# Edge stage of a graph network: messages summed as three bf16 parts on bf16 one-hots, in place of f32 products

## The chip, the cores and the metric

One NeuronCore of a Trainium2 chip runs the whole program. The metric is the device time of one launch in microseconds (us). The engines are TensorE (PE; its weight loads are listed apart as PEld), VectorE (DVE), ScalarE (ACT), GpSimd (POOL) and SyncE (SP). A measured time is the median of some runs without a profile; the profile is one further execution.

## The reference, cut to what matters

A graph of 6250 nodes with 64 features and 200,000 directed edges goes through four layers, each followed by a residual and a layer norm. The change lies in the fourth:

```
pair_emb = concatenate([node_emb[src], node_emb[dst]], axis=-1)
h = relu(pair_emb @ W1 + b1)
interaction = h @ W2 + b2
gate = sigmoid(interaction @ Wg + bg)
gated = interaction * gate
summed = segment_sum(gated, src, num_segments=N)
counts = segment_sum(ones(src.shape[0]), src, num_segments=N)
pooled = summed / maximum(counts, 1.0)[:, None]
x = layernorm(x + pooled)
```

## The kernel before, in words

The first three layers take the span up to about 2146 us. They are not touched. The fourth layer then splits `pair_emb @ W1` in two products per node (one for a source, one for a destination), and what is left for an edge is to fetch two rows of 64 numbers, add them, and go on. This is the **edge stage**, up to about 4990 us.

Edges are sorted by source and cut into groups of 512 (`G` = 4 runs of `P` = 128 edges); there are 391 groups. A source tile is 128 nodes. A group whose edges touch two tiles is worked on twice, once for each, so there are `ITEMS` = 440 **items**. One item takes these steps, each on an engine of its own:

- POOL fetches the destination rows of a group with four indirect transfers (L1089), 128 rows each, into `BGT`, a ring of eight groups. Before it uses a slot again it waits on `b_copied`, that is on the copy of the group that lay there.
- SP loads the group's source numbers as rows (`SROW`, L1219).
- ACT `copy_part` copies the source tile's rows to `AT` (L1382) and the group's fetched rows to `BT` (L1387). The second copy waits until POOL has seen the group land.
- DVE `make_hot_t` builds `OT`, a bf16 one-hot with nodes on partitions (L918).
- PE `hidden`: three bf16 products of `AT` with `OT` (L1723) spread the source rows over 512 edges, and four f32 products of `BT` with an identity (L1726) add the destination rows. ACT `hidden` applies the relu to `H` (L1394).
- PE `interact`: four f32 products of `H` with `W2` and `W2 @ Wg` side by side (L1736). ACT `gate` makes the sigmoid `SG` (L1400).
- DVE `gated` multiplies the two to `MG` (L934), f32, 4 x 64 message columns and a column of ones for the count.
- DVE `make_hot` builds `OS`, four f32 one-hots with edges on partitions (L926).
- PE `sum_edges`: four f32 products of `OS` with `MG` into 65 columns (L1748), which add up the messages of a source. An f32 product is eight records in the trace for each four in the program (two passes).
- DVE `add_sum` adds these 65 columns to `total` in the column of the item's tile (L943).

The order on each engine is written out by hand in a loop of four items. PE does `hidden(i)`, `interact(i-1)`, `sum_edges(i-2)`. DVE does `make_hot_t(i)`, `gated(i-2)`, `add_sum(i-3)`, `make_hot(i)`. ACT does `hidden(i)`, `copy_part(i+2)`, `gate(i-1)`. Between the engines stand semaphores: `sum_edges(i)` waits for `gated_ready` and `os_ready`; `interact(i)` waits for `h_ready`; `hidden(i)` waits for `ot_ready`, `at_ready` and `b_copied`.

Of the kernel before, what the change touches and what calls it, by code (L numbers as in the profile page):

```python
# [9 lines left out]
F32 = mybir.dt.float32  # L10
BF16 = mybir.dt.bfloat16
# [4 lines left out]
P = 128  # L16
NODES = 6250
EDGES = 200000
D = 64
# [64 lines left out]
G = 4  # L84
# [53 lines left out]
def build_gnn(nc, x_in, src_in, dst_in, w0, b0, u1, v1, w2l, b2l, w1, b1, w2, b2, wg, bg, out):  # L138
# [11 lines left out]
    with ExitStack() as ctx:  # L150
# [3 lines left out]
        def sem(name):  # L154
            return ctx.enter_context(nc.semaphore(name))
# [4 lines left out]
        iota_f = sb("iota_f", [P, P], F32)  # L160
        iota_b = sb("iota_b", [P, P], BF16)
# [122 lines left out]
        src_items = stage_f[:, 0:ITEMS_PAD * G]  # L284
# [18 lines left out]
        AT = ring(4, 3 * D, BF16)  # L303
        SROW = ring(4, G * P, BF16)
        OT = ring(2, G * P, BF16)
        OS = ring(4, G * P, F32).rearrange("p s (j n) -> p s j n", j=G)
        SG = ring(2, G * D, F32).rearrange("p s (j f) -> p s j f", j=G)
        MG = ring(2, G * (D + 1), F32).rearrange("p s (j f) -> p s j f", j=G)
        H = ring(2, G * P, F32)
        gidx = sb("gidx", [P, SPAN * G], I32)  # L310

        ps = ctx.enter_context(nc.psum_tensor("ps", [P, 8, 512], F32))
# [86 lines left out]
        os_ready = sem("os_ready")  # L399
# [3 lines left out]
        gate_ready = sem("gate_ready")  # L403
        gated_ready = sem("gated_ready")
        sum_ready = sem("sum_ready")
        sum_taken = sem("sum_taken")
        stored_out = sem("stored_out")

# [41 lines left out]
        def _(e):  # L450
            q = Seq(e, dve)
# [66 lines left out]
            for n, s in enumerate(plan):  # L518
# [8 lines left out]
                for half in range(halves):  # L527
# [54 lines left out]
            for k in range(WB):  # L582
                n = min(P, WINDOWS - k * P)
# [313 lines left out]
            b_rows(EG - 1)  # L897


            q.done(e.memset(MG[:, :, :, D:D + 1], 1.0))  # L900
            q.done(e.memset(H[D:D + 1, :, :], 1.0))
            for g in range(EG):
                t0, t1 = group_tiles(g)
# [9 lines left out]
            def make_hot_t(i, rnd, s, first):  # L913

                e.wait_ge(srow_landed[s], 16 * rnd + 16)
                if not first:
                    e.wait_ge(h_ps_ready, i - 1)
                e.tensor_scalar(OT[:, s % 2, :], SROW[:, s, :], part_f[:, 0:1], None,  # L918
                                ALU.is_equal).then_inc(ot_ready, 1)

            def make_hot(i, s, first):

                if not first:
                    e.wait_ge(sum_ready, i - 3)
                for j in range(G):
                    ins = e.tensor_scalar(OS[:, s, j, :], iota_f[:], src_items[:, bass.ds(G * i + j, 1)],  # L926
                                          None, ALU.is_equal)
                ins.then_inc(os_ready, 1)

            def gated(i, u, first):  # L930
                e.wait_ge(gate_ready, i + 1)
                if not first:
                    e.wait_ge(sum_ready, i - 1)
                e.tensor_tensor(MG[:, u, :, 0:D], SG[:, u, :, :],  # L934
                                ps[:, 2 + u, :].rearrange("p (j f) -> p j f", j=G)[:, :, 0:D],
                                ALU.mult).then_inc(gated_ready, 1)

            def add_sum(i, u):
                tile_reg = e.snap(e.value_load(tile_tab[0:1, bass.ds(i, 1)], min_val=0, max_val=NTP - 1))
# [8 lines left out]
            for i in range(4):  # L948
                make_hot_t(i, 0, i, i < 2)
                if i >= 2:  # L950
                    gated(i - 2, i % 2, i < 4)
                if i >= 3:
                    add_sum(i - 3, (i - 3) % 2)
                make_hot(i, i, True)
            with e.Fori(1, ITEMS // 4) as r:
                for s in range(4):
                    i = 4 * r + s
                    make_hot_t(i, r, s, False)
                    gated(i - 2, s % 2, False)
                    add_sum(i - 3, (s + 1) % 2)  # L960
                    make_hot(i, s, False)
            for i in (ITEMS - 2, ITEMS - 1):
                gated(i, i % 2, False)
            for i in range(ITEMS - 3, ITEMS):
                add_sum(i, i % 2)
            e.wait_ge(sum_taken, ITEMS + 1)
# [456 lines left out]
        def _(e):  # L1423
# [51 lines left out]
            for m in range(COLS // P):  # L1475
                ins = e.transpose(turn_ps[:, m * P:(m + 1) * P], keys[last % 2][:, m * P:(m + 1) * P], ident[:])
# [263 lines left out]
            def sum_edges(i, s, first):  # L1740

                u = s % 2
                e.wait_ge(gated_ready, i + 1)
                e.wait_ge(os_ready, i + 1)
                if not first:
                    e.wait_ge(sum_taken, i)
                for j in range(G):
                    ins = e.matmul(ps[:, 4 + u, 0:D + 1], OS[:, s, j, :], MG[:, u, j, :], start=(j == 0),  # L1748
                                   stop=(j == G - 1))
                ins.then_inc(sum_ready, 1)  # L1750

            e.wait_ge(dve, mark["a_split"])
# [38 lines left out]
```

## Time and profile before

| what | us |
|---|---|
| median of three runs (4983.54 to 5002.84) | 4994.31 |
| profiled execution, its own time | 5026.81 |
| its span, first to last instruction | 5025.0 |
| edge stage inside the span | 2146.4 to 4990 |
| mean granted TensorE clock over the span | 0.78 |

The granted clock is given as a share of 2.4 GHz: 1.00 is 2.4 GHz and 0.50 is 1.2 GHz, the two levels it has. An engine's busy time counts its instructions, not its waits. "Idle before" is time in which an engine waited ahead of a group of instructions, with the instruction that ended the wait. "Remote" names a release whose sender the trace does not show, and "issue" a wait that the profile has no other cause for.

### The profile page before, as it was taken

What the parts mean: (1) busy time and instruction counts of PE and PEld (TensorE: products, weight loads), DVE (VectorE), ACT (ScalarE), POOL (GpSimd) and SP (SyncE); (2) the same over time, 40 slices, a digit from 0 to 9 for tenths busy, and PEclk for the clock granted to TensorE, in tenths of its full rate; (3) what the DMA queues carried; (4) which work ended last, traced back from release to release, by engine and by line L of the source; (5) the groups of instructions that cost most, each with busy time, mean ns of one, the idle gap of its engine ahead of it and who ended that gap; (6) DMA issues with size and microseconds to landing.
All of it is one profiled execution on the core that took longest, in us unless ns stands there. A gap on an engine that the chain in (4) does not pass through costs nothing.

```text
span 5025.0 us, 126573 instructions
## 1 busy us (share of the span) xinstructions
PE 4097.2 (82%) x39351; PEld 3195.6 (64%) x39352; DVE 2184.7 (43%) x6634; ACT 1762.8 (35%) x3890; POOL 1588.3 (32%) x1694
## 2 busy tenths in 40 slices
PE   6872688888798989857888978888778898889896
PEld 3441344444598989846766767777667676677675
DVE  9998899999502111322222222222222222222224
ACT  7861688888300000222222222222222222222221
POOL 0000100000000000155555555555555555555552
PEclk9985899999899999957776676666776667766665
DMA  1000122222698888611111111111111111111211
GB/s 39 4 2 9 73 102 105 112 102 102 248 328 304 313 299 310 210 35 39 40 40 39 40 38 39 38 39 38 38 40 39 38 39 38 39 40 39 40 40 24
DMA packets 182862, 444.87 MB, mean 89 GB/s; under 512 B 52923, under 2 KB 111555, under 8 KB 156959
## 3 DMA queue, kind: packets, MB, share of 16 engines
q1 hardware_dynamic: 131503, 387.98, 22.7%
q0 software_dynamic: 51040, 53.55, 5.6%
q8 instruction: 105, 1.72, 0.1%
q10 hardware_dynamic: 144, 1.05, 0.1%
q14 instruction: 70, 0.57, 0.0%
HBM read 356.29 MB, written 86.12 MB: 88 GB/s over the span
## 4 chain that ended last, share of the span: by engine, by line
PE 53%; DVE 13%; issue 11%; another core or an unknown queue 11%; ACTq 6%; ACT 4%; DMA 1%; DVEq 1%; POOL 0%; SPq 0%; PEldq 0%; POOLq 0%
PE ps L1576 13%; PE ps L1726 9%; PE ps L1748 8%; PE ps L1736 8%; DVE x L558 7%; PE ps L1723 7%; PE ps L1550 6%; DVE rows L712 3%; ACTq L1385 2%; ACTq L1379 2%; ACTq L1384 2%; ACT stage L1306 1%; PE ps L1469 1%; ACT x L1400 1%
## 5 line engine op out<-in xcount | busy, mean ns | idle before, releaser
L1089 POOL DMA_INDIRECT x<-b_table,gidx x1568 | 1487.9, 949 | 1300.8 <-ACT x L1387 797.4
L934 DVE TENSOR_TENSOR x<-x,ps 128x256 f32<-128x256 f32 x440 | 185.3, 421 | 1640.8 <-ACT x L1400 1429.8
L1394 ACT ACTIVATE x<-ps,b1col 64x512 f32<-64x512 f32 x440 | 299.0, 680 | 1545.7 <-remote 792.5
L1736 PE MATMUL ps<-w2cat,x 65*128 65x128 f32 x3520 | 711.1, 360 | 102.9 <-ACT x L1394 68.0
L1726 PEld LDWEIGHTS ps<-ident,x 128*64 128x64 f32 x3520 | 621.3, 192 | 221.4 <-issue 189.5
L1748 PE MATMUL ps<-x 128*128 128x65 f32 x3520 | 653.9, 348 | 125.9 <-DVE x L934 106.0
L1736 PEld LDWEIGHTS ps<-w2cat,x 65*128 65x128 f32 x3520 | 600.4, 256 | 226.2 <-issue 156.1
L1726 PE MATMUL ps<-ident,x 128*64 128x128 f32 x3520 | 699.0, 360 | 54.5 <-issue 54.1
L1550 PE MATMUL ps<-rows 128*128 128x448 bf16 x2272 | 616.4, 400 | 147.9 <-DVE rows L712 69.6
L1748 PEld LDWEIGHTS ps<-x 128*128 128x128 f32 x3520 | 631.6, 268 | 152.1 <-DVE x L934 131.4
L1723 PE MATMUL ps<-x 128*64 128x512 bf16 x1320 | 540.4, 536 | 167.1 <-issue 117.7
L1550 PEld LDWEIGHTS ps<-rows 128*128 128x128 bf16 x2272 | 329.0, 145 | 435.2 <-issue 309.4
L712 DVE TENSOR_SCALAR rows<-iota_c,x 128x448 bf16<-128x448 bf16 x2272 | 577.2, 327 | 27.8 <-PE ps L1550 26.4
L1576 PE MATMUL ps<-x,rows 128*128 (+1 forms) x13230 | 413.7, 194 | 57.5 <-issue 39.0
L1576 PEld LDWEIGHTS ps<-x,rows 128*128 128x128 bf16 x13230 | 402.8, 99 | 68.3 <-issue 63.3
L1306 ACT ACTIVATE stage<-ps 128x448 bf16<-128x448 f32 x700 | 387.3, 557 | 117.5 <-PE ps L1550 108.3
L558 DVE TENSOR_TENSOR x<-x 128x512 f32<-128x512 f32 (+5 forms) x570 | 394.4, 750 | 16.8 <-ACT x L1267 11.4
L1290 ACT ACTIVATE ps<-zero_col 128x448 f32<-128x448 f32 x707 | 395.2, 569 | 0.0
L926 DVE TENSOR_SCALAR x<-iota_f,stage 128x128 f32<-128x128 f32 x1760 | 393.3, 299 | 0.1
L1387 ACT ACTIVATE x<-x 128x256 f32 x442 | 184.1, 416 | 436.0 <-issue 377.0
L1723 PEld LDWEIGHTS ps<-x 128*64 128x64 bf16 x1320 | 138.6, 135 | 301.9 <-issue 233.7
L1576 PE MATMUL ps<-x 128*128 (+1 forms) x8820 | 275.0, 194 | 19.1 <-issue 18.9
(271 smaller groups left out, 2610.7 us busy)
## 6 DMA issues: line engine op xcount, KB each, us to landing
rows<-adjacency SPq DMA_DIRECT2D x90, 1024.0 KB, 5.7
adjacency<-stage SPq DMA_DIRECT2D x50, 1568.0 KB, 5.2
x<-adjacency SPq DMA_DIRECT2D x60, 1024.0 KB, 5.8
x<-src_rows SPq DMA_DIRECT2D x440, 128.0 KB
rows<-adjacency SPq DMA_DIRECT2D x90, 544.0 KB, 4.9
x<-adjacency SPq DMA_DIRECT2D x60, 544.0 KB, 5.3
x<-b_table,gidx POOLq DMA_INDIRECT x1568
key_rows<-x ACTq DMA_DIRECT2D x1, 1024.0 KB, 4.3
```

The costliest lines, as they stand in the source:

```text
L558: ins = e.tensor_tensor(view(b, high, down), view(a, 0, down), view(a, 1, down), op)
L712: ins = e.tensor_scalar(hot_dst[:, k, :], iota_c[:], rel_col[:, bass.ds(i0 + k, 1)], None, ALU.is_equal)
L926: ins = e.tensor_scalar(OS[:, s, j, :], iota_f[:], src_items[:, bass.ds(G * i + j, 1)], None, ALU.is_equal)
L1089: e.indirect_dma_start(out=BGT[:, s, j, :], out_offset=None, in_=b_table, in_offset=bass.IndirectOffsetOnAxis(ap=gidx[:, u * G + j:u * G + ...
L1290: e.activation(ps[:, bank, 0:WIN], repeat(zero_col[:], WIN), ACT.Copy).then_inc(evicted, 1)
L1306: e.activation(stage[:, h, v * WIN:(v + 1) * WIN], ps[:, v % RINGW, 0:WIN], ACT.Copy).then_inc(strip_out, 1)
L1550: e.matmul(psf[:, bass.ds(at_bank, WIN)], hot_src[:, k // HOTS, :, k % HOTS], hot_dst[:, k % HOTS, :], start=False, stop=False, skip_group ...
L1576: ins = e.matmul(acc_ps[:, t, :], tile_rows[n][:, c:c + P], x3[:, bass.ds(r * SLOTS + ((layer + 1) % 2 * NTP + n), 1), k * D:(k + 1) * D]. ...
L1723: e.matmul(ps[0:D, u, :], AT[:, s, k * D:(k + 1) * D], OT[:, u, :], start=(k == 0), stop=False, skip_group_check=True)
L1726: ins = e.matmul(ps[0:D, u, j * P:(j + 1) * P], BT[:, s, j * D:(j + 1) * D], ident[:], start=False, stop=(j == G - 1), skip_group_check=True)
L1736: ins = e.matmul(ps[:, 2 + u, j * P:(j + 1) * P], H[0:D + 1, u, j * P:(j + 1) * P], w2cat[:], start=True, stop=True)
L1748: ins = e.matmul(ps[:, 4 + u, 0:D + 1], OS[:, s, j, :], MG[:, u, j, :], start=(j == 0), stop=(j == G - 1))
```

## The change

`OS` becomes bf16 (0 and 1 are exact there) and is made from `iota_b`. The f32 messages `MG` are split by DVE into three bf16 parts `MP`: the first is `MG` cast to bf16, then the first part is taken off `MG` in f32, the rest is cast to the second part, and what is left after that is written as the third. So DVE does five instructions where it did one multiplication, and each of the four that are new waits for the one ahead of it. The four one-hots of the next item stand between them, and no longer behind `add_sum`. `sum_edges` does twelve bf16 products, three for each run of 128 edges, into the same 65 columns, and waits on `msg_parts` (the third part) in place of `gated_ready` (the multiplication). ACT's `gate` and PE's `interact` still wait on `gated_ready`.

```
-        OS = ring(4, G * P, F32).rearrange("p s (j n) -> p s j n", j=G)
+        OS = ring(4, G * P, BF16).rearrange("p s (j n) -> p s j n", j=G)
...
-        MG = ring(2, G * (D + 1), F32).rearrange("p s (j f) -> p s j f", j=G)
+        MG = ring(2, G * D, F32).rearrange("p s (j f) -> p s j f", j=G)
+        MP = ring(2, 3 * G * (D + 1), BF16).rearrange("p s (k j f) -> p s k j f", k=3, j=G)
...
+            def hot(i, s, j):
+                return e.tensor_scalar(OS[:, s, j, :], iota_b[:], src_items[:, bass.ds(G * i + j, 1)], None,
+                                       ALU.is_equal)
...
-            def gated(i, u, first):
+            def gated_parts(i, u, first, i_hot, s_hot, first_hot):
                 e.wait_ge(gate_ready, i + 1)
                 if not first:
                     e.wait_ge(sum_ready, i - 1)
-                e.tensor_tensor(MG[:, u, :, 0:D], SG[:, u, :, :],
-                                ps[:, 2 + u, :].rearrange("p (j f) -> p j f", j=G)[:, :, 0:D],
+                v, parts = MG[:, u, :, :], MP[:, u, :, :, 0:D]
+                e.tensor_tensor(v, SG[:, u, :, :], ps[:, 2 + u, :].rearrange("p (j f) -> p j f", j=G)[:, :, 0:D],
                                 ALU.mult).then_inc(gated_ready, 1)
+                if not first_hot:
+                    e.wait_ge(sum_ready, i_hot - 3)
+                hot(i_hot, s_hot, 0)
+                e.wait_ge(gated_ready, i + 1)
+                e.tensor_copy(parts[:, 0, :, :], v).then_inc(msg_split, 1)
+                hot(i_hot, s_hot, 1)
+                e.wait_ge(msg_split, 3 * i + 1)
+                e.tensor_tensor(v, v, parts[:, 0, :, :], ALU.subtract).then_inc(msg_split, 1)
+                hot(i_hot, s_hot, 2)
+                e.wait_ge(msg_split, 3 * i + 2)
+                e.tensor_copy(parts[:, 1, :, :], v).then_inc(msg_split, 1)
+                hot(i_hot, s_hot, 3).then_inc(os_ready, 1)
+                e.wait_ge(msg_split, 3 * i + 3)
+                e.tensor_tensor(parts[:, 2, :, :], v, parts[:, 1, :, :], ALU.subtract).then_inc(msg_parts, 1)
...
                     make_hot_t(i, r, s, False)
-                    gated(i - 2, s % 2, False)
+                    gated_parts(i - 2, s % 2, False, i, s, False)
                     add_sum(i - 3, (s + 1) % 2)
-                    make_hot(i, s, False)
...
-                e.wait_ge(gated_ready, i + 1)
+                e.wait_ge(msg_parts, i + 1)
                 e.wait_ge(os_ready, i + 1)
...
                 for j in range(G):
-                    ins = e.matmul(ps[:, 4 + u, 0:D + 1], OS[:, s, j, :], MG[:, u, j, :], start=(j == 0),
-                                   stop=(j == G - 1))
+                    for k in range(3):
+                        w = D if k else D + 1
+                        ins = e.matmul(ps[:, 4 + u, 0:w], OS[:, s, j, :], MP[:, u, k, j, 0:w],
+                                       start=(j == 0 and k == 0), stop=(j == G - 1 and k == 2), skip_group_check=True)
```

VectorE, the last of the four items in the loop of the edge stage, before. L918 is the one-hot `OT`, L934 the multiplication, L943 `add_sum`, L926 the first of the four one-hots `OS`.

```order
L918 TENSOR_SCALAR x<-x,part_f 128x512 [waits h_ps_ready,srow_landed3]
L934 TENSOR_TENSOR x<-x,ps 128x4x64 [waits sum_ready,gate_ready]
...
L943 ISA [waits sum_taken,sum_ready]
L943 TENSOR_TENSOR stage<-stage,ps 128x65
L926 ISA [waits sum_ready]
L926 TENSOR_SCALAR x<-iota_f,stage 128x128
```

The same item after the change. L921 is `OT`, L941 the multiplication, L925 a one-hot `OS`, L947 and L953 the casts, L950 and L956 the subtractions, L979 `add_sum`.

```order
L921 TENSOR_SCALAR x<-x,part_f 128x512 [waits h_ps_ready,srow_landed3]
L941 TENSOR_TENSOR x<-x,ps 128x256 [waits sum_ready,gate_ready]
L925 ISA [waits sum_ready]
L925 TENSOR_SCALAR x<-iota_b,stage 128x128
L947 CAST x<-x 128x4x64 [waits gated_ready]
...
L950 TENSOR_TENSOR x<-x 128x256 [waits msg_split]
...
L953 CAST x<-x 128x4x64 [waits msg_split]
...
L956 TENSOR_TENSOR x<-x 128x4x64 [waits msg_split]
...
L979 ISA [waits sum_taken,sum_ready]
L979 TENSOR_TENSOR stage<-stage,ps 128x65
```

The one-hots have moved from behind `add_sum` to between the five steps on the message, and `add_sum` is now the last of the item.

TensorE, one item of the loop before, from `interact` (L1736) over `sum_edges` (L1748) to the next `hidden` (L1723):

```order
L1736 MATMUL ps<-w2cat,x 128x128 [waits gated_ready,h_ready]
L1736 MATMUL ps<-w2cat,x 128x128 x3
L1748 MATMUL ps<-x 128x65 [waits sum_taken,os_ready,gated_ready]
L1748 MATMUL ps<-x 128x65 x3
L1717 REGISTER_ALU
L1723 MATMUL ps<-x 64x512 [waits b_copied,h_ready,ot_ready,at_ready]
```

After the change `interact` is L1772, `sum_edges` L1786 and `hidden` L1759:

```order
L1772 MATMUL ps<-w2cat,x 128x128 [waits gated_ready,h_ready]
L1772 MATMUL ps<-w2cat,x 128x128 x3
L1786 MATMUL ps<-x 128x65 [waits sum_taken,os_ready,msg_parts]
L1786 MATMUL ps<-x 128x64 x2
L1786 MATMUL ps<-x 128x65
...
L1759 MATMUL ps<-x 64x512 [waits b_copied,h_ready,ot_ready,at_ready]
```

Four instructions have become twelve (the pattern of one of 65 and two of 64 columns four times over), and the wait names `msg_parts`. Nothing else on TensorE has moved.

## Rows read from the trace of the kernel before

**Rows 1.** The page's first line.

```profile
span 5025.0 us, 126573 instructions
```

**Rows 2.** Window: us, busy us (records) of PE, PEld, DVE, ACT, POOL; clock, DMA, GB/s.

```profile
2146.40:4990.00 2843.60, 2409.86 (x11880) 1958.73 (x11880) 773.16 (x3074) 752.94 (x1764) 1475.94 (x1565) 0.67 0.18 38
```

**Rows 3.** Windows of 7 us: first and last full at clock 0.50.

```profile
2192.00:2199.00 7.00, 7.00 (x29) 5.68 (x28) 1.03 (x5) 1.01 (x2) 4.62 (x5) 0.50 0.24 62
...
4978.00:4985.00 7.00, 7.00 (x34) 6.67 (x33) 0.42 (x1) 1.73 (x4) 0.00 (x0) 0.50 0.00 0
```

**Rows 4.** Timeline of PE from 2857: start, us, engine, line, operation, count.

```profile
2857.28 1.49 PE L1723 MATMUL ps<-x 128*64 128x512 bf16 x3
...
2862.28 1.81 PE L1748 MATMUL ps<-x 128*128 128x65 f32 x8
2864.01 1.49 PE L1723 MATMUL ps<-x 128*64 128x512 bf16 x3
```

**Rows 5.** Timeline of POOL in the same stretch; in brackets the idle time before.

```profile
2863.84 0.94 POOL L1089 DMA_INDIRECT x<-b_table,gidx  x1 [1.94 <-ACT x L1387]
...
2870.51 0.94 POOL L1089 DMA_INDIRECT x<-b_table,gidx  x1 [1.97 <-ACT x L1387]
```

**Rows 6.** Timeline of DVE in the same stretch.

```profile
2863.37 0.42 DVE L934 TENSOR_TENSOR x<-x,ps 128x256 f32<-128x256 f32 x1 [4.32 <-ACT x L1400]
...
2864.47 0.89 DVE L926 TENSOR_SCALAR x<-iota_f,stage 128x128 f32<-128x128 f32 x4
```

**Rows 7.** Windows: bf16 products of 64 columns (L1576) at either clock.

```profile
1316.10:1319.30 3.20, 3.20 (x58) 3.15 (x59) 2.88 (x7) 0.00 (x0) 0.00 (x0) 0.50 1.00 422
1350.00:1400.00 50.00, 49.60 (x1657) 48.88 (x1653) 0.00 (x0) 0.00 (x0) 0.00 (x0) 1.00 0.99 366
```

**Rows 8.** Groups of DVE by form: count, busy us, mean ns, idle before.

```profile
L558 DVE TENSOR_TENSOR x<-x 128x256 f32<-128x256 f32 x48 | 16.6, 420 | 0.2
L755 DVE CAST x<-AGG 128x512 bf16<-128x512 f32 x18 | 7.7, 427 | 0.6
L755 DVE CAST x<-AGG 128x128 bf16<-128x128 f32 x3 | 0.7, 227 | 0.1
```

**Rows 9.** Waits of the edge stage: waiter, releaser, us in total, times, longest.

```profile
POOL x L1089 <- ACT x L1387: 797.4, 200, 10.9
ACT x L1394 <- remote: 792.5, 114, 10.9
...
PE ps L1748 <- DVE x L934: 106.0, 93, 5.8
```

**Rows 10.** Timeline of all engines, 3363 to 3389, cut to one stall.

```profile
3368.12 0.94 POOL L1089 DMA_INDIRECT x<-b_table,gidx  x1 [5.01 <-ACT x L1387]
...
3369.31 1.00 PE L1748 MATMUL ps<-x 128*128 128x65 f32 x8
...
3371.04 1.04 PE L1726 MATMUL ps<-ident,x 128*64 128x128 f32 x8
...
3375.36 0.23 DVE L943 TENSOR_TENSOR stage<-stage,ps 128x65 f32 x1 [3.56 <-PE ps L1748]
...
3376.86 0.94 POOL L1089 DMA_INDIRECT x<-b_table,gidx  x1 [0.30 <-issue]
...
3379.66 0.68 ACT L1394 ACTIVATE x<-ps,b1col 64x512 f32<-64x512 f32 x1 [8.40 <-remote]
...
3382.43 0.42 DVE L934 TENSOR_TENSOR x<-x,ps 128x256 f32<-128x256 f32 x1 [5.69 <-ACT x L1400]
...
3382.91 0.94 POOL L1089 DMA_INDIRECT x<-b_table,gidx  x1 [5.10 <-ACT x L1387]
3382.91 1.97 PE L1748 MATMUL ps<-x 128*128 128x65 f32 x8 [0.32 <-DVE x L934]
```

**Rows 11.** Chain that ended last, within the edge stage, by line.

```profile
by line: another core or an unknown queue 19.0%; PE ps L1726 15.2%; PE ps L1748 13.8%; PE ps L1736 13.6%; PE ps L1723 12.4%; issue 11.7%; ACTq L1385 3.1%; ACTq L1379 3.0%; ACTq L1384 2.8%; ACT x L1400 1.5%; DVE x L934 0.9%; ACT x L1394 0.6%
```

**Rows 12.** Groups by form, edge stage.

```profile
L1089 POOL DMA_INDIRECT x<-b_table,gidx x1552 | 1472.6, 949 | 1296.1 <-ACT x L1387 797.4 <-issue 489.6 <-DMA x<-b_table,gidx 9.1
```

More of the change, by code:

```diff
@@ L405, in build_gnn @@
         sum_ready = sem("sum_ready")
+        msg_split = sem("msg_split")
+        msg_parts = sem("msg_parts")
         sum_taken = sem("sum_taken")
@@ L897, in _ @@
             b_rows(EG - 1)
-            q.done(e.memset(MG[:, :, :, D:D + 1], 1.0))
+            q.done(e.memset(MP[:, :, 0, :, D:D + 1], 1.0))
             q.done(e.memset(H[D:D + 1, :, :], 1.0))
@@ L925, in make_hot @@
                 for j in range(G):
-                    ins = e.tensor_scalar(OS[:, s, j, :], iota_f[:], src_items[:, bass.ds(G * i + j, 1)],
-                                          None, ALU.is_equal)
+                    ins = hot(i, s, j)
                 ins.then_inc(os_ready, 1)
-            def gated(i, u, first):
+            def gated_parts(i, u, first, i_hot, s_hot, first_hot):
                 e.wait_ge(gate_ready, i + 1)
@@ L933, in gated, with last_parts @@
                     e.wait_ge(sum_ready, i - 1)
-                e.tensor_tensor(MG[:, u, :, 0:D], SG[:, u, :, :],
-                                ps[:, 2 + u, :].rearrange("p (j f) -> p j f", j=G)[:, :, 0:D],
+                v, parts = MG[:, u, :, :], MP[:, u, :, :, 0:D]
+                e.tensor_tensor(v, SG[:, u, :, :], ps[:, 2 + u, :].rearrange("p (j f) -> p j f", j=G)[:, :, 0:D],
                                 ALU.mult).then_inc(gated_ready, 1)
+                if not first_hot:
[12 more added lines that the diff above has]
+                e.tensor_tensor(parts[:, 2, :, :], v, parts[:, 1, :, :], ALU.subtract).then_inc(msg_parts, 1)
+            def last_parts(i, u):
+                e.wait_ge(gate_ready, i + 1)
+                e.wait_ge(sum_ready, i - 1)
+                v, parts = MG[:, u, :, :], MP[:, u, :, :, 0:D]
+                e.tensor_tensor(v, SG[:, u, :, :], ps[:, 2 + u, :].rearrange("p (j f) -> p j f", j=G)[:, :, 0:D],
+                                ALU.mult).then_inc(gated_ready, 1)
+                e.wait_ge(gated_ready, i + 1)
+                e.tensor_copy(parts[:, 0, :, :], v).then_inc(msg_split, 1)
+                e.wait_ge(msg_split, 3 * i + 1)
+                e.tensor_tensor(v, v, parts[:, 0, :, :], ALU.subtract).then_inc(msg_split, 1)
+                e.wait_ge(msg_split, 3 * i + 2)
+                e.tensor_copy(parts[:, 1, :, :], v).then_inc(msg_split, 1)
+                e.wait_ge(msg_split, 3 * i + 3)
+                e.tensor_tensor(parts[:, 2, :, :], v, parts[:, 1, :, :], ALU.subtract).then_inc(msg_parts, 1)
             def add_sum(i, u):
@@ L950, in _ @@
                 if i >= 2:
-                    gated(i - 2, i % 2, i < 4)
+                    gated_parts(i - 2, i % 2, i < 4, i, i, True)
+                else:
+                    make_hot(i, i, True)
                 if i >= 3:
                     add_sum(i - 3, (i - 3) % 2)
-                make_hot(i, i, True)
             with e.Fori(1, ITEMS // 4) as r:
@@ L958, in _ @@
                     make_hot_t(i, r, s, False)
-                    gated(i - 2, s % 2, False)
+                    gated_parts(i - 2, s % 2, False, i, s, False)
                     add_sum(i - 3, (s + 1) % 2)
-                    make_hot(i, s, False)
             for i in (ITEMS - 2, ITEMS - 1):
-                gated(i, i % 2, False)
+                last_parts(i, i % 2)
             for i in range(ITEMS - 3, ITEMS):
```

## The prediction

> **What bounds the kernel now.** I read the page first, for the span [rows 1] and for where the edge stage lies, then that stage in one window. There TensorE is busy for 2409.86 of 2843.60 us, GpSimd for 1476, VectorE for 773 and ScalarE for 753, at a mean granted clock of 0.67 [rows 2]. 2843.60 us over 440 items are 6.46 us an item. No engine is busy all the time, so the mean hides that the stage has two ways of running. I then read it in steps of 7 us, about one item each.
>
> In 123 of the 406 windows of 7 us between 2150 and 4992, TensorE is busy for all of the 7 us at clock 0.50, which is 1.2 GHz; the first and the last are shown [rows 3]. That is 861 us in which nothing but TensorE counts. Its timeline there [rows 4] repeats every 2864.01 - 2857.28 = 6.73 us; of these the sum of the messages (L1748) takes 2864.01 - 2862.28 = 1.73 us. So 861 / 6.73 = 128 items run like that. In the same stretch GpSimd waits about 1.95 us ahead of each group of four gathers, for the copy of an older group by ScalarE [rows 5]; a group takes 2870.51 - 2863.84 = 6.67 us, of which the gathers and what lies between them are 6.67 - 1.97 = 4.70 us.
>
> The other 312 items share 2843.6 - 861 = 1983 us, 6.35 us each, and a faster clock does not help them much. The timeline around 3370 shows why [rows 10]. GpSimd issues eight gathers in one run, from 3368.12 to 3377.80. Meanwhile TensorE starts a sum at 3369.31 that lasts 1.00 us, yet VectorE sees it done at 3375.36, and ScalarE sees the identity products (started at 3371.04, 1.04 us long) at 3379.66, 1.9 us behind the end of the run. Only then can ScalarE copy a group, and GpSimd starts again at 3382.91. ScalarE's relu has 114 waits of this kind, 792.5 us in all, and their releaser is not in the trace [rows 9]. I call it a late completion and do not know its cause. The cycle from one run to the next, 3382.91 - 3368.12 = 14.79 us for two groups in this instance, is made of the gathers, the delay behind them and one pass through ScalarE. How long TensorE's own products take is not in it.
>
> **The sum on TensorE.** Eight f32 records fall away, twelve bf16 ones come. The nearest row for a bf16 product of 64 columns with its own weights is that of the second layer (L1576): 58 in 3.20 us at clock 0.50, 55 ns each, and 1657 in 49.60 us at clock 1.00, 30 ns each [rows 7]. Twelve are 0.66 us or 0.36 us. At clock 0.50 the sum gets shorter by 1.73 - 0.66 = 1.07 us; at 1.00 by at most 1.00 - 0.36 = 0.64 us. Where TensorE is all that counts this is 128 x 1.07 = **-137 us**. GpSimd allows it: an item of 6.73 - 1.07 = 5.66 us is still more than the 4.70 us of the gathers, but its pause shrinks to about 0.9 us. The bounds of this term are the two rivals below, in which those items gain less or all items gain.
>
> **The split on VectorE.** The trace has no cast of 256 elements; it has one of 512 (427 ns) and one of 128 (227 ns) [rows 8], so about 0.29 us, between these bounds. A subtraction is taken as the f32 one of 256 elements, 420 ns [rows 8]. The four new steps are 2 x 0.29 + 2 x 0.42 = 1.42 us an item. That is 440 x 1.42 = 625 us more on an engine that is busy for 773 of 2844 us, so what hides it is VectorE's own idle time; the last multiplication before waited 4.32 us for its sigmoid [rows 6]. It can't become the bound: 773 + 625 is half of the stage.
>
> What counts is the chain. Before, the sum could start when the multiplication was done. Now it waits for four more steps in a row, and four one-hots stand between them. These took 0.89 us as f32 [rows 6]. So the third part comes 1.42 us later if the one-hots are free, 1.42 + 0.89 = 2.31 us later if they keep their price. I take 2.0: bf16 one-hots write half the bytes, but the waits from step to step keep them from overlapping. In the steady stretch this costs nothing. The multiplication there ends at 2863.79 and the sum of that item starts one round later, at 2862.28 + 6.73 = 2869.01 [rows 4, 6], 5.2 us behind; with 1.07 us off the round and 2.0 us on the chain, 2.2 us are left. It costs where TensorE already waits for the multiplication: 93 times, 106 us [rows 9], mostly behind a late completion, as at 3382.91 [rows 10]. There the sum starts up to 2.0 us later and is 1.07 us shorter: 93 x 0.93 = 86 us if it all lies on the path, nothing if GpSimd's cycle hides it. At 3382.91 GpSimd has already been restarted when the sum starts, and goes its own way; the identity products of the second group's item come behind the sum. I take half, **+43 us**.
>
> **The moved one-hots.** They leave the place between `add_sum` and the next `OT`, so `OT` follows `add_sum` at once, 0.9 us earlier than before when `add_sum` is the late one. `add_sum` itself now stands behind the third part: up to 2.0 us later. What is queued behind it is the `OT` of the next item, which TensorE's next `hidden` waits for. Where the sigmoid came last, `OT` moves by 2.0 - 0.9 = +1.1 us; where `add_sum` did, by -0.9 us. In the steady stretch `add_sum` waits for the sum anyway, and `OT` is made a full item ahead. I put this at nothing, with the 0.9 us of slack in that order as its cover; if the cover were gone, it would be part of the +86 us above, since the same sum and the same stalled places are meant.
>
> **The rest.** The weight of the gathers, ScalarE's work and SP's loads don't change. The late completions are taken as unchanged.
>
> **Sum.** 5026.8 (the profiled execution) - 137 + 43 = 4932.8. That execution is 5026.8 - 4994.3 = 32.5 us over the median, so **4900 us**, 1.9% less.
>
> **Rivals.** What a measurement of this kernel can tell from no change is about 0.5%, 25 us.
>
> First, the steady stretches turn into the other kind. Their pause on GpSimd falls from 1.95 to 0.9 us, and late completions stand beside gathers without a long pause [rows 10]. Then the 128 items gain 6.73 - 6.35 = 0.38 us, 49 us in all, and the split's +43 takes it back: 4994 - 49 + 43 = 4988. For it: nothing in the trace shows TensorE-bound items with such a short pause. Against: part of the shorter sum would remain in the others.
>
> Second, slower: the late completions get longer. TensorE gets 31 records an item in place of 27 (4 more for the sum, 3, 8 and 8 stay); if completions are held back while gathers are issued, more records are held back, and all pairs of groups run like the 14.79 us of [rows 10]. 391 / 2 x 14.79 = 2891 us against 2844, +48 us, so 5042; with half of the split's wait in each pair (196 x 0.46 = 90 us) 5132. It decides from the point where the mean pair takes over 14.5 us (2844 / 196). For it: 19.0% of the chain is such unexplained time [rows 11]. Against: the shorter sum leaves more room for the same number of releases.
>
> Third, relief everywhere. The sum's line has 13.8% of the chain of the stage [rows 11], 392 us; if it all shrinks from 1.73 to 0.66, 392 x 0.62 = 243 us go, and nothing comes back: 4751. Against: the chain puts time on TensorE that GpSimd's cycle would take up.
>
> Fourth, GpSimd is held up. Each of the two casts of an item could keep it from preparing a gather, 2 x 0.29 x 391 = 227 us if GpSimd were always on the path. It waits for ScalarE for 797.4 us in the stage [rows 9], so I take half, 114 us: 4900 + 114 = 5014. Against: the gathers' mean is 949 ns over the stage beside 773 us of VectorE's work, and 0.94 us in a steady row [rows 5, 12]. The Trainium skill, "SBUF - State Buffer", section "SBUF: two separate sides", speaks for it: VectorE and GpSimd share a pair of ports, taken for a whole instruction, and a copy of f32 inside SBUF in VectorE's two-port mode keeps GpSimd from writing the descriptors of its transfers. No row here shows such a copy beside a gather, since the casts that the trace has lie in other stages.
>
> **How the numbers follow.** My forecast 0.38, the first rival 0.18, slower by late completions 0.24, relief everywhere 0.12, GpSimd held up 0.08. Its own range is 4850 (nothing of the split on the path: 4857) to 4950 (all of it: 4943). The range for 8 in 10 reaches from the third rival, 4740, to the second's end, 5130. Faster is the forecast and the third rival, 0.50; within 0.5% the first and half of what GpSimd's hold would give, 0.20; slower the rest, 0.30.
>
> **What would show it.** Right: steady items of about 5.7 us with a sum of 0.66 us at clock 0.50; the relu's late releases about as many as 114; TensorE's wait on the third part up from 106 us by at most 190; gathers at 0.95 us. Wrong: no steady stretch left (first rival); longer waits with an unseen releaser, or pairs of groups over 14.5 us (second); gathers clearly over 0.95 us (fourth); the 6.35 us items shortened (third). What would upset it most is the late completion, whose cause I don't know: if it depends on what TensorE issues, everything outside the 128 items moves.

## The result, and the profile after

The changed kernel takes 5186.75 us (median of eight runs, 5183.13 to 5194.51) where the kernel before takes 4997.08 us: 1.0384 of it, 95% interval 1.0367 to 1.0401. It is slower by 190 us, and outside the range that I gave. One of the eight runs of the kernel before took 5839.14 us, in a slower state, and the ratio goes by the others. The profiled execution has a span of 5195.0 us where it was 5025.0 [rows 1].

All of it lies in the edge stage, whose window grows from 2843.6 [rows 2] to 3013.6 us, 6.85 us an item. The columns are those of rows 2:

```profile
2146.40:5160.00 3013.60, 2110.93 (x13640) 1585.07 (x13640) 1179.39 (x4837) 741.50 (x1765) 1503.63 (x1565) 0.69 0.16 36
```

TensorE is busy for 2111 us in place of 2410, with 13,640 records in place of 11,880. So it has lost 299 us of work and the stage is 170 us longer. The clock is not what costs this: its mean over the stage rose from 0.67 to 0.69. The stretches in which nothing but TensorE counted are gone. Of the windows of 7 us that are full at clock 0.50 there were 123 [rows 3]; 11 of 430 are left, of which these are the first and the last:

```profile
2654.00:2661.00 7.00, 7.00 (x37) 5.63 (x36) 3.50 (x16) 1.73 (x4) 3.37 (x4) 0.50 0.25 56
...
4985.00:4992.00 7.00, 7.00 (x37) 5.57 (x36) 3.21 (x15) 1.73 (x4) 3.42 (x4) 0.50 0.23 52
```

Where the time is now is in the waits. The relu is L1430 now, ScalarE's copy L1423, the gathers L1125, the third part L956 and the sum L1786; the lines answer to [rows 9]:

```profile
ACT x L1430 <- remote: 1459.4, 168, 11.2
...
POOL x L1125 <- ACT x L1423: 1031.2, 215, 10.3
...
PE ps L1786 <- DVE x L956: 318.5, 179, 6.4
```

The relu's releases by a sender that the trace does not show were 114 with 792.5 us and are 168 with 1459.4 us. GpSimd's wait for ScalarE's copy went from 797 to 1031 us. In the chain that ended last, the unknown releaser takes 34.8% of the stage where it had 19.0% [rows 11], and the sum's line 3.2% where it had 13.8%:

```profile
by line: another core or an unknown queue 34.8%; issue 17.8%; PE ps L1762 8.1%; PE ps L1759 6.9%; ACTq L1421 4.6%; ACTq L1415 4.2%; ACTq L1420 4.1%; PE ps L1772 4.0%; PE ps L1786 3.2%; DVE x L925 2.5%; ACT x L1436 2.3%; DVE x L956 1.3%; ACT
```

One cycle of the changed kernel, from one run of eight gathers to the next, shows both what the sum has gained and what the cycle makes of it:

```profile
3370.37 0.42 DVE L941 TENSOR_TENSOR x<-x,ps 128x256 f32<-128x256 f32 x1 [3.73 <-ACT x L1436]
...
3370.85 0.94 POOL L1125 DMA_INDIRECT x<-b_table,gidx  x1 [4.77 <-ACT x L1423]
...
3372.12 0.43 DVE L956 TENSOR_TENSOR x<-x 128x256 bf16<-128x256 f32 x1
...
3372.61 0.83 PE L1786 MATMUL ps<-x 128*128 128x65 bf16 x12 [0.44 <-DVE x L956]
...
3375.72 1.91 PE L1762 MATMUL ps<-ident,x 128*64 128x128 f32 x8
...
3379.81 0.98 POOL L1125 DMA_INDIRECT x<-b_table,gidx  x1 [0.30 <-issue]
...
3380.08 0.38 PE L1759 MATMUL ps<-x 128*64 128x512 bf16 x1 [0.59 <-issue]
...
3380.80 0.39 PE L1759 MATMUL ps<-x 128*64 128x512 bf16 x1 [0.34 <-issue]
...
3382.21 0.58 PE L1759 MATMUL ps<-x 128*64 128x512 bf16 x1 [1.03 <-issue]
...
3382.43 0.68 ACT L1430 ACTIVATE x<-ps,b1col 64x512 f32<-64x512 f32 x1 [9.40 <-remote]
...
3387.93 0.94 POOL L1125 DMA_INDIRECT x<-b_table,gidx  x1 [7.14 <-ACT x L1423]
```

The twelve records of the sum take 0.83 us at the slow clock (eight took 1.81 [rows 4]). Yet the identity products that start at 3375.72 and are 1.91 us long are seen by the relu at 3382.43, 1.64 us behind the end of the last gather, and GpSimd starts again at 3387.93: 17.1 us for this pair of groups, 3013.6 / 195.5 = 15.4 us on average, where it was 2843.6 / 195.5 = 14.5.

TensorE itself stops as well. The three products of L1759 above belong to one group, and the program has no wait between them; still 0.34 and 1.03 us pass idle. Pauses of over 0.3 us inside such a group come to 120 (90 us in all) in the kernel before and to 360 (325 us) here. In 108 and 315 of them TensorE had begun 45 to 55 records since the first gather of the run.

### The profile page after: what moved, and what is told of

Its sections match the earlier page's. It is cut to its first block, busy times and chain, and to the rows that moved or that the text cites. A ratio compares the mean times of both kernels' runs of the same rounds, so it can differ in the third digit from the quotient of the medians.

```text
span 5195.0 us, 133052 instructions
## 1 busy us (share of the span) xinstructions
PE 3802.9 (73%) x41111; PEld 2827.5 (54%) x41112; DVE 2591.1 (50%) x8394; ACT 1750.0 (34%) x3890; POOL 1615.5 (31%) x1694
## 4 chain that ended last, share of the span: by engine, by line
PE 34%; another core or an unknown queue 20%; DVE 16%; issue 15%; ACTq 9%; ACT 4%; DVEq 1%; DMA 1%; POOL 0%; SPq 0%; PEldq 0%; POOLq 0%
PE ps L1612 13%; DVE x L561 7%; PE ps L1586 6%; PE ps L1762 5%; PE ps L1759 4%; DVE rows L715 4%; ACTq L1421 3%; ACTq L1415 2%; ACTq L1420 2%; PE ps L1772 2%; PE ps L1786 2%; DVE x L925 1%; ACT x L1436 1%; ACT stage L1342 1%
## 5 line engine op out<-in xcount | busy, mean ns | idle before, releaser
L1125 POOL DMA_INDIRECT x<-b_table,gidx x1568 | 1515.6, 967 | 1466.0 <-ACT x L1423 1031.2
L1430 ACT ACTIVATE x<-ps,b1col 64x512 f32<-64x512 f32 x440 | 298.5, 679 | 1796.7 <-remote 1459.4
L1762 PEld LDWEIGHTS ps<-ident,x 128*64 128x64 f32 x3520 | 640.6, 197 | 323.5 <-issue 299.1
L1762 PE MATMUL ps<-ident,x 128*64 128x128 f32 x3520 | 730.1, 367 | 118.1 <-issue 116.9
L941 DVE TENSOR_TENSOR x<-x,ps 128x256 f32<-128x256 f32 x438 | 183.5, 419 | 1246.4 <-ACT x L1436 1182.7
L1759 PE MATMUL ps<-x 128*64 128x512 bf16 x1320 | 554.8, 539 | 242.9 <-issue 174.1
L1786 PE MATMUL ps<-x 128*128 128x64 bf16 (+1 forms) x5280 | 329.8, 216 | 533.0 <-DVE x L956 318.5
L1772 PE MATMUL ps<-w2cat,x 65*128 65x128 f32 x3520 | 655.4, 342 | 24.0 <-ACT x L1430 14.3
L1772 PEld LDWEIGHTS ps<-w2cat,x 65*128 65x128 f32 x3520 | 555.7, 240 | 139.7 <-issue 110.7
L1786 PEld LDWEIGHTS ps<-x 128*128 128x128 bf16 x5280 | 271.5, 112 | 585.9 <-DVE x L956 360.6
L925 DVE TENSOR_SCALAR x<-iota_b,stage 128x128 bf16<-128x128 bf16 x1760 | 450.6, 256 | 0.0
L979 DVE TENSOR_TENSOR stage<-stage,ps 128x65 f32 x440 | 98.0, 223 | 534.7 <-remote 301.6
L1759 PEld LDWEIGHTS ps<-x 128*64 128x64 bf16 x1320 | 138.9, 134 | 394.9 <-issue 353.1
L1423 ACT ACTIVATE x<-x 128x256 f32 x442 | 184.0, 416 | 427.1 <-issue 345.9
```

The lines of the kernel that those rows point to most:

```text
L925: return e.tensor_scalar(OS[:, s, j, :], iota_b[:], src_items[:, bass.ds(G * i + j, 1)], None, ALU.is_equal)
L1125: e.indirect_dma_start(out=BGT[:, s, j, :], out_offset=None, in_=b_table, in_offset=bass.IndirectOffsetOnAxis(ap=gidx[:, u * G + j:u * G + ...
L1759: e.matmul(ps[0:D, u, :], AT[:, s, k * D:(k + 1) * D], OT[:, u, :], start=(k == 0), stop=False, skip_group_check=True)
L1762: ins = e.matmul(ps[0:D, u, j * P:(j + 1) * P], BT[:, s, j * D:(j + 1) * D], ident[:], start=False, stop=(j == G - 1), skip_group_check=True)
L1772: ins = e.matmul(ps[:, 2 + u, j * P:(j + 1) * P], H[0:D + 1, u, j * P:(j + 1) * P], w2cat[:], start=True, stop=True)
L1786: ins = e.matmul(ps[:, 4 + u, 0:w], OS[:, s, j, :], MP[:, u, k, j, 0:w], start=(j == 0 and k == 0), stop=(j == G - 1 and k == 2), skip_gro ...
```

## The experiments

Four theories were to be told apart: **R**, completions are held while GpSimd gathers once some number of TensorE records has been issued, so 31 records an item hurt; **C**, the chain from the multiplication to the third part hurts; **V**, VectorE's added work as such hurts, beside GpSimd; **P**, the sum being short hurts, since it takes GpSimd's pauses away. Each ratio is to the kernel before in the same series on the same chip. There were four series, each on another chip, in which the kernel before took 5006, 5085, 5004 and 4987 us.

**One bf16 part.**

```
-                e.tensor_tensor(v, SG[:, u, :, :], ps[:, 2 + u, :].rearrange("p (j f) -> p j f", j=G)[:, :, 0:D],
+                e.tensor_tensor(parts[:, 0, :, :], SG[:, u, :, :], ps[:, 2 + u, :].rearrange("p (j f) -> p j f", j=G)[:, :, 0:D],
                                 ALU.mult).then_inc(gated_ready, 1)
...
-                e.tensor_copy(parts[:, 0, :, :], v).then_inc(msg_split, 1)
...
-                    for k in range(3):
+                    for k in range(1):
```

> Messages summed as one bf16 part only (the two lower parts are left out): four bf16 products an item, VectorE writes the product straight to bf16, no split; 23 TensorE records an item. Theory R (late completions go by the number of records that TensorE issues while GpSimd gathers): well below the kernel before, under 4850 us, and ScalarE's late releases by an unseen sender under 790 us. Theory C (the third part comes 2 us later and that is what the stalled cycles lose): also under 4950 us. Theory P (the shorter sum alone takes GpSimd's pauses away, which brings the late completions): about 5150 us or more.

Measured: 1.0039 (1.0017 to 1.0061), 5023.06 us. None of the theories had this. TensorE has 4 records less an item than the kernel before and, at the slow clock, over 1 us less work; VectorE has as many instructions; and the time stays. So the shorter sum gains nothing here even with fewer records, and theory P, which had 5150 us, is out as the cause of the whole loss. Why fewer records gained nothing isn't separated: GpSimd's runs without a pause of 0.6 us got longer at the same time, 45 of twelve gathers where the kernel before has 2. The trace shows a completion held over a run of twelve gathers, of which these are the first and the last:

```profile
2888.47 0.94 POOL L1108 DMA_INDIRECT x<-b_table,gidx  x1 [4.67 <-ACT x L1406]
...
2891.94 1.91 PE L1745 MATMUL ps<-ident,x 128*64 128x128 f32 x8
...
2893.78 2.08 PE L1755 MATMUL ps<-w2cat,x 65*128 65x128 f32 x8
2893.97 0.68 ACT L1413 ACTIVATE x<-ps,b1col 64x512 f32<-64x512 f32 x1 [3.69 <-issue]
...
2902.29 0.94 POOL L1108 DMA_INDIRECT x<-b_table,gidx  x1 [0.30 <-issue]
2905.52 0.38 ACT L1419 ACTIVATE x<-ps 128x256 f32<-128x256 f32 x1 [9.08 <-remote]
```

The relu at 2893.97 saw its products (2891.94, 1.91 us long) at once, behind 4 + 3 + 8 = 15 records issued since the run began. The next completion, that of the eight products at 2893.78 (records 16 to 23), was due at 2895.86 and seen at 2905.52, 2.3 us behind the last gather.

**Twelve products without a split.**

```
+            q.done(e.memset(MP[:, :, 1:3, :, :], 0.0))
...
-                e.tensor_copy(parts[:, 0, :, :], v).then_inc(msg_split, 1)
...
-                e.tensor_tensor(parts[:, 2, :, :], v, parts[:, 1, :, :], ALU.subtract).then_inc(msg_parts, 1)
```

> Twelve bf16 products as in the change, but the second and third part are zeros written once, and VectorE does no split (the lower parts are left out): 31 TensorE records, VectorE with seven instructions an item as before. Theory R: about 5150 to 5190 us, like the change. Theory C: under 4950 us. Theory P: about 5150 to 5190 us. VectorE's own extra work as the cause (theory V): about 4950 us.

Measured: 1.0159 (1.0142 to 1.0176), 5090.19 us. Eight records more than in the run above, the same VectorE: +1.2%. Theories C and V don't reach this, R does in sign, and it explains less than half of the change.

**The split alone.**

```
-                e.wait_ge(msg_parts, i + 1)
+                e.wait_ge(gated_ready, i + 1)
...
+                    ins = e.matmul(ps[:, 4 + u, 0:D + 1], OS[:, s, j, :], MG[:, u, j, :], start=(j == 0), stop=(j == G - 1))
```

> The split and the moved one-hots on VectorE as in the change, its parts unused; TensorE sums f32 products on f32 one-hots as before and waits for the multiplication alone. Theory R: as before, 4985 to 5020 us. Theory C: as before, since nothing waits for the third part but VectorE's own queue, at most 5040 us. Theory V: about 5150 us or more. Theory P: as before.

Measured: 1.0122 (1.0106 to 1.0139), 5065.33 us. All four missed: R, P and C said no change, V said as much as the whole. VectorE's work costs 1.2% though TensorE waits for none of it directly. GpSimd's gathers show a cost, 1002 ns each where they took 949, which is 81 us more busy time than in [rows 12] in a kernel that takes 60 us longer:

```profile
L1127 POOL DMA_INDIRECT x<-b_table,gidx x1551 | 1553.8, 1002 | 1258.4 <-ACT x L1425 819.7 <-issue 420.1 <-DMA x<-b_table,gidx 18.6
```

VectorE's order puts the next `OT` and `add_sum` behind the split too. How much of the 1.2% comes that way isn't told apart.

**One gather of four.**

```
-                for j in range(G):
+                for j in range(G - 1, G):
```

> The changed kernel with one gather of 128 rows for each group in place of four (three quarters of the fetched rows are left out). All theories that lay the late completions to the gathers: they go away, the releases by an unseen sender fall under 300 us, and the stage runs at what TensorE and the split need, 3.6 to 5.7 us an item, 4000 to 4700 us in all. If the late completions stay (over 1000 us of such waits), the gathers are not their cause.

Measured: 0.8288 (0.8274 to 0.8302), 4147.97 us, and no wait in the stage is left whose releaser is unseen. The gathers are what holds the completions, and the changed sum, with TensorE's 31 records, runs at (4147.97 - 2146) / 440 = 4.5 us an item beside them when they are few.

**Eight records more in the kernel before.**

```
+                for j in range(8):
+                    e.matmul(ps[0:D, 6, j:j + 1], AT[:, s, 0:D], OT[:, u, 0:1], start=True, stop=True, skip_group_check=True)
```

> The kernel before with eight more bf16 products of one column an item on TensorE, into a bank that nothing reads, between the source and the identity products: 35 records an item in place of 27, VectorE untouched, the f32 sum untouched. By the rows of 64 columns (55 ns at clock 0.50) they add at most 0.44 us of TensorE time an item. Theory R (a budget of some 16 to 20 records while GpSimd gathers, behind which completions are held): more held completions, late releases by an unseen sender from about 790 to over 1000 us, 5070 to 5250 us. Rival theory P (the bf16 sum hurts only because it is shorter and takes GpSimd's pauses away): only the steady stretches get longer, 128 items by 0.44 us, 5050 us, and held completions at most as many as before.

Measured: 1.0375 (1.034 to 1.0409), 5282.35 us, 197 us more. That is theory R's 70 to 250 us; P's 50 us is too little. TensorE's own longer items can't be all of it: 177 windows of 7 us are full at clock 0.50, which is 177 x 7 / (6.73 + 0.44) = 173 items, and at 0.44 us they make at most 76 us.

```profile
ACT x L1394 <- remote: 1176.2, 143, 17.1
...
DVE stage L943 <- remote: 408.4, 102, 6.5
```

On this chip the kernel with the one-hots moved (the next run) takes as long as the kernel before, and has

```profile
ACT x L1394 <- remote: 1020.0, 137, 11.9
...
DVE stage L943 <- remote: 166.9, 45, 10.7
```

So the late releases grow by 156 us at the relu and by 242 us at `add_sum`, with VectorE and the f32 sum untouched. TensorE's pauses inside a group go from 113 (106 us) to 346 (331 us).

**The one-hots moved.**

```
+                    make_hot(i, s, False)
                     add_sum(i - 3, (s + 1) % 2)
-                    make_hot(i, s, False)
```

> The kernel before with one edit of the change alone: the four f32 one-hots stand ahead of the addition of the sum and no longer behind it. Expected by the prediction: nothing, within 0.5% of the kernel before. Rival: the addition comes up to 0.9 us later and the next one-hot of the nodes 0.9 us earlier, which the stalled cycles feel: 30 to 60 us either way.

Measured: 0.9998 (0.9972 to 1.0024). The move costs nothing.

**A pause on GpSimd.**

```
+                for k in range(4):
+                    e.memset(idle[:, k, :], 0.0).then_inc(idle_done, 1)
                 again, first = not first, first and u < RING
```

> The kernel before with four small writes on GpSimd (about 1.9 us) ahead of each group of four gathers, so that eight gathers never follow each other without a pause. Theory: completions are held while GpSimd gathers and are let go about 1.7 us behind the last gather, so with a pause behind each group almost none is held across groups. Then GpSimd needs 6.9 us a group, 2700 us, and TensorE at 1.2 GHz 6.73 us an item, 2961 us: 4990 to 5110 us, no better than before, with late releases under 300 us. Rival: holding does not go by the runs of gathers, and the time grows by 391 x 1.9 us = 743 us where GpSimd is on the path: 5300 us or more.

Measured: 0.9478 (0.9447 to 0.951), 4825.85 us. Better than expected: the relu's late releases are down to 15 with 42.4 us, and TensorE, which I had taken at 1.2 GHz throughout, was granted 0.71 of 2.4 GHz in the stage.

> The changed kernel with the same pause on GpSimd ahead of each group. Theory (holding goes by the runs of gathers, and the shorter sum counts once it is gone): at 1.2 GHz 5.66 us an item, 2490 us, under GpSimd's 2700 us, so 4850 to 4950 us. Theory R adds: 26 records would fall into a run of four gathers, more than 16 to 20, so some are still held to 1.7 us behind each run, 5000 to 5100 us. Rival: as the changed kernel or worse, over 5190 us.

Measured: 0.963 (0.9599 to 0.9662), 4901.2 us. The change with a pause beats the kernel before, and the kernel before with a pause beats both. The relu has 26 late releases with 77.6 us, and the change still costs 1.5 points. What theory R added here (5000 to 5100 us, with the 26 records that fall into a run of four gathers) missed.

**The chain cut.**

```
-                v, parts = MG[:, u, :, :], MP[:, u, :, :, 0:D]
+                v, parts = MG[:, u, :, :], MZ[:]
...
-                e.wait_ge(msg_parts, i + 1)
+                e.wait_ge(gated_ready, i + 1)
```

> All of the change's work with its chain cut: VectorE multiplies and splits as in the change, into buffers that nothing reads, and TensorE sums twelve bf16 products of a constant, waiting for the multiplication alone (the messages are left out of the sum). Compared with the change (1.038 of the kernel before), what is missing is only TensorE's wait for the third part. Records (1.016) and VectorE's work beside the gathers (1.012) added up give 1.028; if they account for all but the chain, 1.025 to 1.031. If the chain is worth nothing, 1.036 to 1.040. If the chain is most of it, 1.02 or less.

Measured: 1.0315 (1.0286 to 1.0344), 5154.4 us, just over the band of 1.025 to 1.031. Records and VectorE's work nearly add up to it (1.59% + 1.22% = 2.8%); the wait for the third part is what is left to 1.0384, 0.7%, with about 0.3% of uncertainty.

**Four wide products.**

```
-                    for k in range(3):
-                        w = D if k else D + 1
-                        ins = e.matmul(ps[:, 4 + u, 0:w], OS[:, s, j, :], MP[:, u, k, j, 0:w], ...)
+                    ins = e.matmul(ps[:, 4 + u, 0:3 * (D + 1)], OS[:, s, j, :], MP[:, u, :, j, :].rearrange("p k f -> p (k f)"), ...)
```

> The changed kernel, complete, with four bf16 products of 195 columns an item (the three parts side by side) in place of twelve, so 23 records in place of 31; VectorE folds the three sums with one more reduction of 195 elements and then adds. Theory R: 1.004 (the one-part kernel with 23 records) + 0.012 for VectorE's work + about 0.01 for the chain = 1.02 to 1.03 of the kernel before, clearly below the change's 1.038. Rival (records don't matter, the split does): 1.035 to 1.05, since VectorE has still more to do.

Measured: 1.0107 (1.007 to 1.0144), 5065.16 us. The whole computation of the change with 23 records in place of 31, and more work on VectorE, takes away 2.8 of the 3.8%. It even lies below R's band; the rival is out. TensorE has no pause inside a group here.

**Shorter pauses in the kernel before**, of two writes, and then of three in the same place.

```
-                for k in range(4):
+                for k in range(2):
```

> The kernel before with two small writes on GpSimd ahead of each group (about 0.95 us) in place of four. If completions come free only 1.7 us behind the last gather, this pause is too short and some are held again: 0.96 to 0.99 of the kernel before, with over 100 late completions. If any gap frees them, GpSimd needs 0.95 us less a group, 391 x 0.95 = 371 us, and TensorE becomes the bound: 0.90 to 0.93.

> The kernel before with three small writes (about 1.4 us). Between the two: if 1.7 us are needed with what GpSimd does anyway between groups, 0.93 to 0.95; if completions are held again, 0.95 to 0.98.

Measured: 0.9856 (0.9826 to 0.9886) with two, 0.9285 (0.9263 to 0.9307) with three, 4646.22 us, a little under its band. Between these two the holding sets in again:

```profile
ACT x L1402 <- remote: 731.2, 135, 9.7
```

with two (135 late releases), and

```profile
ACT x L1402 <- remote: 44.8, 15, 3.3
```

with three (15). GpSimd's timeline with two and then with three shows the pauses themselves:

```profile
3000.56 0.95 POOL L1097 DMA_INDIRECT x<-b_table,gidx  x1 [0.30 <-issue]
3001.50 0.87 POOL L1078 MEMSET idle<- 1x448 bf16 x2
3002.53 0.95 POOL L1097 DMA_INDIRECT x<-b_table,gidx  x1 [0.16 <-issue]
```

```profile
3006.30 0.94 POOL L1097 DMA_INDIRECT x<-b_table,gidx  x1 [0.30 <-issue]
3007.23 1.28 POOL L1078 MEMSET idle<- 1x448 bf16 x3
3008.68 0.95 POOL L1097 DMA_INDIRECT x<-b_table,gidx  x1 [0.16 <-issue]
```

Between the end of a group's last gather and the next group's first lie 3002.53 - 3001.51 = 1.02 us with two and 3008.68 - 3007.24 = 1.44 us with three. With three GpSimd hardly ever waits for ScalarE and is itself the bound, at about 6.3 us a group.

**What remains without long holds.** The same pause of three writes in the changed kernel, in the kernel with one part, and in the one with wide products:

> The changed kernel with the pause of three small writes (about 1.4 us) on GpSimd ahead of each group, which brought the kernel before to 0.929. If what is left of the change's cost without held completions lies in GpSimd's gathers beside VectorE (0.05 to 0.15 us a group, as with the pause of four), GpSimd's cycle is the bound and the time is 20 to 70 us over the kernel before with this pause: 0.933 to 0.945. If 31 records an item bring held completions back at this pause, over 0.95 with over 100 late ones. If the shorter sum pays at last, under 0.925.

> One bf16 part only (the two lower parts are left out), no split, with the same pause: 23 records, the least TensorE time, VectorE as before. If GpSimd's cycle of 6.24 us a group is the bound, nothing is gained over the kernel before with this pause: 0.925 to 0.932. If TensorE still counts, 0.90 to 0.92.

> The complete changed sum with four products of 195 columns and the same pause: 23 records and the most work on VectorE. If only GpSimd's gathers beside VectorE's work count, as the changed kernel with this pause or up to 0.01 over it: 0.935 to 0.95. If records still count, below that kernel.

Measured: 0.947 (0.9434 to 0.9507), 0.928 (0.9241 to 0.9318) and 0.9495 (0.9458 to 0.9531), to be read beside 0.9285 for the kernel before with this pause. Without the split there is no difference, whatever TensorE does; with it the cost is 1.9 to 2.1 points, with 31 records or with 23. The first came out 0.2 points over my band. Short holds remain even here: of the completions due with 20 to 31 records in a run of four gathers, 196 of 236 come over 1.2 us late in the changed kernel, with a median of 1.6 us. But the relu's late releases make only 56.4 us (17 of them), and TensorE has no pause inside a group. So this rest is VectorE's, and it lies on GpSimd. The two groups of rows are those of GpSimd in the kernel before and in the changed one, both with the pause (count, busy us, mean ns):

```profile
L1097 POOL DMA_INDIRECT x<-b_table,gidx x1553 | 1482.1, 954 | 444.8 <-issue 399.4 <-POOL idle L1078 28.9 <-DMA x<-b_table,gidx 15.5
L1078 POOL MEMSET idle<- 1x448 bf16 x1164 | 518.2, 480 | 0.1
```

```profile
L1133 POOL DMA_INDIRECT x<-b_table,gidx x1551 | 1543.2, 995 | 444.4 <-issue 378.8 <-POOL idle L1114 58.0 <-ACT x L1431 6.7
L1114 POOL MEMSET idle<- 1x448 bf16 x1161 | 540.4, 501 | 0.1
```

The gathers are 61 us longer in all and the writes 22 us, together 83 us of the 4730.0 - 0.9285 x 4986.6 = 100 us. Against the kernel with one part and this pause, on the same chip, it is 91 of 94 us. The timeline shows how one gather gets longer:

```profile
2217.07 0.41 DVE L959 TENSOR_TENSOR x<-x 128x256 bf16<-128x256 f32 x1
2217.15 1.16 POOL L1133 DMA_INDIRECT x<-b_table,gidx  x1 [0.30 <-issue]
```

It begins 0.08 us into the last subtraction and takes 1.16 us in place of 0.94. Of 426 gathers that lie beside this subtraction (L959) in that trace, 84% take over 1 us; of the 388 beside no work of VectorE, none.

## Why the prediction was wrong

**The term of the steady stretches failed.** I wrote 128 items x 1.07 us = -137 us. The 1.07 us were about right: the twelve records take 0.83 us as a group where eight took 1.81. But an item of 6.73 us left GpSimd a pause of 1.95 us behind each group [rows 5], and I let it shrink to 0.9 us. That is less than the 1.02 us with which the kernel with two writes still had 135 late releases; with 1.44 us there were 15. The steady stretch is gone, 11 windows in place of 123, and runs of four gathers with a pause of over 0.6 us behind them went from 131 to 67, those of eight from 112 to 143. I had named this as the first rival and priced it by the other items, 6.35 us; it is right in kind, and the changed kernel's items came to 6.85.

**"The late completions are taken as unchanged" failed.** They went from 792.5 to 1459.4 us on the relu alone. That is the second rival, which I had given 0.24 and priced at 5042, at most 5132: right in its place and sign, too low in price: it took each pair of groups at 14.79 us, and they came to 15.4. Its reason, more records held, is what the runs show.

Take every completion that fell due in a run of seven and more gathers, by the end of its last product, and call it late when neither its semaphore rose nor its waiter went on within 1.2 us. In the kernel before, 4 of 153 were late with fewer than 12 records begun since the run's first gather, and 199 of 206 with 16 to 27. In the changed kernel it is 1 of 132 with fewer than 12, 44 of 69 with 12 to 15 (all of them the sum's), and 219 of 219 with 20 to 31. It goes by records and not by time alone. Of the completions due 1.5 to 2.5 us into a run, in the nine kernels with all four gathers and no added pause, 6 of 226 were late with 8 to 11 records, 34 of 70 with 12 to 15, and 131 of 139 with 16 to 19. So some 12 to 16 records come through in a run of gathers: over half of an item of 23, half or less of an item of 31.

**The split on VectorE was about right in its parts.** The casts took 300 and 310 ns (0.29 us taken), the subtractions 415 and 423 ns (0.42); from the end of the multiplication at 3370.79 to the end of the third part at 3372.55 are 1.76 us where I took 2.0. TensorE's wait for it is 318.5 us, 22 us over the most I had allowed. Its price on the path, +43 us, is near the 0.7% (35 us) between the changed kernel and the one with the chain cut.

**"The moved one-hots: nothing" was right**, 0.9998.

**The fourth rival was left out of the sum and should have been a term.** VectorE's work beside the gathers costs 1.2% alone (60 us) and 100 us where GpSimd is the bound. In the changed kernel itself the gathers grew less, from 949 to 966 ns. And the place was wrong: I took the two casts, and it is above all the subtractions. In the changed kernel with the pause of three, a gather takes 0.947 us on average beside the multiplication, which has one input in PSUM, and 1.11 us beside the last subtraction, whose inputs are both in SBUF; beside the first cast (L950 there) it takes 0.95 us. The Trainium skill, "SBUF - State Buffer", section "SBUF: two separate sides", names two kinds of VectorE instructions that can take the shared pair of ports from GpSimd for a whole instruction: one in a two-port mode, and one with two inputs in SBUF, the latter only against a GpSimd instruction that reads SBUF. For the second kind the trace agrees: the gather reads its row numbers (`gidx`) from SBUF, and 1.11 us stand against 0.947. For the casts it doesn't show.

Put together: 0.4% for the short sum with 23 records, 1.2% for eight records more (1.0039 to 1.0159), 1.2% for VectorE's work and 0.7% for the chain are 3.5% of the measured 3.8%. These shares are not fixed prices. Eight records cost 1.2% here, 2.8% between the wide and the narrow products, and 3.75% in the kernel before. The split with its chain, 1.9% by these shares, costs 0.7% between the kernel with one part and the one with wide products. What the runs show is that each counts, and that most of the 3.8% goes when the records go.

What stays open is why completions are held. The runs show that it takes gathers on GpSimd and some 12 to 19 TensorE records since the last pause, that TensorE itself mostly goes on to some 50 before it stops, and that 1.44 us without a gather let nearly all of them go while 1.02 us don't; what in the chip does it isn't shown.

## What to carry to other kernels

Before a sum is cut into more and shorter products, look whether anything waits for TensorE's busy time at all: here a sum with half of the records, and much less work, left the kernel as slow as it was (1.0039). Where GpSimd issues indirect transfers without a pause and releases come late from an unseen sender, count TensorE's records in a run of them, keep them few (one wide product in place of three narrow ones), and try a short pause between the groups: with 1.44 us of it the kernel before runs at 0.9285 of its time, and that version beats both.

## What the runs showed of the hardware that I had not expected

A pause put on an engine that others wait for made the kernel faster: three small writes a group, 0.48 us each, add 518 us of work to GpSimd and take 358 us off the whole. A gather beside a VectorE instruction with two inputs in SBUF takes 1.11 us where it takes 0.95 alone. And TensorE stops between two products of one group, 360 times in the changed kernel, though nothing in the program makes it wait there.
